# Reordered odd attention periods, gate sums one place later, and padding written one item later, in a conditioned attention and mixture-of-experts kernel

## The chip, the cores and the metric

The kernel runs on one core of a Trainium2 chip. The metric is the device time of one execution in microseconds (us), median of several runs; lower is better. The engines are TensorE (PE, with its weight loads PEld), VectorE (DVE), ScalarE (ACT), GpSimd (POOL) and SyncE (SP, which here issues DMAs only).

## The reference

Input x has 32 sequences of 64 tokens with 288 channels, which are 2048 tokens. A second input of 32 x 288 gives each sequence six vectors (shift, scale and gate for attention, the same for the experts).

```python
mod = silu(c) @ w_adaln + b_adaln                    # six 288-vectors per sequence
h = modulate(layernorm(x), sh_msa, sc_msa)
q, k, v = split(h @ w_qkv + b_qkv)                   # 16 heads of width 18
attn = softmax(q k^T / sqrt(18)); o = attn v
x = x + g_msa * (o @ w_proj + b_proj)
xf = modulate(layernorm(x), sh_mlp, sc_mlp)
gates over the 2 largest of 4 logits xf @ w_gate     # softmax over the two
moe = sum of gate * (gelu(xf @ w1[e] + b1[e]) @ w2[e] + b2[e])   # w1: 288 x 1152
return x + g_mlp * moe
```

All of it is float32 in and out.

## The kernel before, in words

The 2048 tokens are 16 tiles of 128 tokens (two sequences each), with the tokens on the partitions. The kernel has two phases. In the first, `period(t)` is run for t = 0 to 15 on each engine. In the second, the rows of the four experts are worked off in items of 256 rows.

**The periods.** Period t does the attention of tile t, and beside it the preparation of later tiles and the end of earlier ones. Two tiles share their projections, so periods come in pairs, even and odd, and u = t // 2 + 1 is the pair of tiles that is prepared. The work on PE comes in jobs: QK is a quarter of the projection of a pair to queries and keys (14 matmuls), T1 the transposes of a normalised tile, V the value projection of a tile (7 matmuls), OT the transposes of the attention output, PJ its projection back (7 matmuls). Float32 operands are split into a high and a low part: after T1 or OT, ACT copies the high part out of PSUM (`evict_x`, `evict_o`) and DVE computes the low part (`lo_of_x`, `lo_of_o`), and the matmuls that use the tile wait for both. Between the jobs PE does `scores(t)`, `max_scores(t+1)` (a bfloat16 copy of the scores, from which DVE's `neg_max` takes each row's maximum), `weigh_values(t)` (probabilities times values), and `move_max(t+1)`, after which DVE's `add_max` adds the maximum to the queries. `scores(t+1)` waits for it.

**What sets the order.** Nothing is scheduled at run time: each engine has its order written out by hand, and semaphores connect them. The jobs take turns in three PSUM banks (`JOBS`, `BANK`, in the order of `own_jobs`), and each waits until the job three places before it has been read (`wait_read`): after a T1 that is DVE's low part, after a V or QK it is ACT's copy, after a PJ it is DVE's residual. `max_scores(t+1)` also waits for the evicted QK jobs and for the exponential of tile t.

**POOL** normalises later tiles (`norm1`, two per even period, for T1 in the next odd period), computes the inverse spread of the second normalisation, and in odd periods sends the rows of two finished tiles to DRAM (`send_rows`, four indirect DMAs), once DVE's `route` has computed their places. In an even period it runs `norm1(t+4)`, `inverse_spread(t-1)`, `norm1(t+5)` in this order.

**The router.** DVE's `gate` multiplies a normalised tile with the four gate vectors and ACT's `sum_logits` sums the four products. `select(w)` ranks the logits of tiles 2w and 2w+1, ACT's `weigh_choice(w)` takes their exponential, PE's `count_places(w)` counts, and `route(w)` computes places. Window w is handled in period 2w+3, and the last after the periods.

**The items.** SP loads the rows of the next item into `xr` (`load_rows`), once the item before has been transposed and `keep_next` has read it, and their gates into `item_g`. PE runs the first layer (line 1405, 63 matmuls), the transposes of the next item's rows, and the second layer (line 1418, 54 matmuls). The weights of the next expert are loaded between items. Rows behind the last row of each expert are filled by five DMAs (`write_padding`), after which SP waits until they have landed. The rows of expert 0's first item are loaded early, while the periods still run, if enough of its rows are there.

Of the kernel before, what the change touches and what calls it, by code (L numbers as in the profile page):

```python
# [37 lines left out]
def adaln_moe_kernel(nc, x, cond, w_ada, b_ada, w_qkv, b_qkv, w_proj, b_proj, w_gate, w1, b1, w2, b2, out):  # L38
# [48 lines left out]
    with ctx:  # L87
# [215 lines left out]
        def own_jobs(t):  # L303

            jobs, even, u = [], t % 2 == 0, t // 2 + 1
            if u < NP:
                jobs.append(("QK", 4 * u + (0 if even else 3)))
            if t > 0:
                jobs.append(("PJ", t - 1))
            if even and u < NP:  # L310
                jobs += [("QK", 4 * u + 1), ("QK", 4 * u + 2)]
            if not even and u < NP:
                if u + 1 < NP:
                    jobs.append(("T1", 2 * u + 2))
                jobs.append(("V", 2 * u))
            jobs.append(("OT", t))
            if not even and u < NP:
                if u + 1 < NP:
                    jobs.append(("T1", 2 * u + 3))
                jobs.append(("V", 2 * u + 1))  # L320
# [54 lines left out]
        def _(sp):  # L375
# [80 lines left out]
            with sp.If(n_early >= IR):  # L456
                sp.dma_start(xr[:], rows_dram[0:IR, 0:XR].rearrange("(i p) c -> p i c", p=P)).then_inc(ld_rows, 16)
# [30 lines left out]
            sp.wait_ge(rows_sent, upto(NP))  # L488

            def write_padding():  # L490
                for e in range(E):
# [7 lines left out]
            with sp.If(end[0] < 2 * IR):  # L499
                write_padding()  # L500
            with sp.If(n_early < IR):
                load_rows(row_of(0))

            def late_padding(first):
                with sp.If(end[0] >= 2 * IR):
                    write_padding()

            def item(n):
# [3 lines left out]
                wait_apart(sp, y_gate, upto(IT * n))  # L512
                load_gates(row_of(n))

            def after_first(first):
                late_padding(first)
                next_w2(0)

            over_items(sp, counts, 0, item, after_first, lambda first: None, lambda first: next_w1(1))
# [150 lines left out]
        def _(act):  # L670
# [84 lines left out]
            for t in range(NT):  # L755
# [3 lines left out]
                if t == NT - 1:  # L759
                    w2_hi(0)  # L760
                first, *others = [job for job in own_jobs(t) if job[0] in evict]
                evict[first[0]](first[1])
                if select_period(chosen) == t:
                    weigh_choice(chosen)
                    chosen += 1
                for kind, n in others:
                    evict[kind](n)
                if t > 0:
                    sum_logits(t - 1)
# [40 lines left out]
        def _(dve):  # L810
# [227 lines left out]
            def period(t):  # L1038
# [3 lines left out]
                for w in chosen:  # L1042
                    select(w)
                if even and t + 1 < NT:
                    neg_max(t + 1)
                if t > 0:
                    residual(t - 1)
                normalise(t)
                if not even and t + 1 < NT:
                    neg_max(t + 1)  # L1050
# [400 lines left out]
```

## Time and profile before

| | |
|---|---|
| median of 3 runs | 581.94 us (580.16 to 582.96) |
| the profiled execution, its own time | 577.66 us |
| its span | 575.9 us |
| PE busy | 476.7 us (83%) |
| PE weight loads busy | 447.8 us (78%) |
| DVE busy | 335.2 us (58%) |
| ACT busy | 252.1 us (44%) |
| POOL busy | 198.3 us (34%) |
| scores of tile 0 begin | at 56.49 us |
| scores of tile 14 begin | at 242.02 us |
| first layer of the first item begins | at 286.35 us |

The span is the time between the first and the last instruction in the trace of one profiled execution; its own time has 1.8 us more around it. Positions in the trace are us from the span's start. Lines of the timeline give start, duration, engine, source line, operation, the tile written and read, shape and count, and in brackets the idle time ahead of it and what ended that.

### The profile page before, as it was taken

To read this page: it belongs to the slowest core of one execution; us is meant where nothing else is said; L and a number is where in the kernel's file an instruction comes from.
4 is the path that set the end of the run, shared out by engine and by line. 5 is a ranking of instruction groups with operands and counts; after the bars stand their busy time and mean duration, and the time that the engine had idled before them with its cause. 6 is when DMAs were issued, how large, how long until landed. Compare 5 with 4: busy or idle time off the path is not lost.

```text
span 575.9 us, 15444 instructions
## 1 busy us (share of the span) xinstructions
PE 476.7 (83%) x5568; PEld 447.8 (78%) x5568; DVE 335.2 (58%) x836; ACT 252.1 (44%) x576; POOL 198.3 (34%) x232
## 2 busy tenths in 40 slices
PE   0857979787979788873297998998999999999990
PEld 0137978787878787763196998997999999999990
DVE  5362476666757576877746555474674455544451
ACT  1014444444444444562265542774674444444440
POOL 6055033374544543034333232224333222223221
PEclk9958988798988889865589999997999999999996
DMA  8685103943523232354658152565222222232320
GB/s 285 219 185 115 45 2 102 298 111 112 126 95 84 94 83 96 84 202 162 213 189 317 37 178 84 169 198 173 73 61 77 72 83 87 85 87 79 87 73 7
DMA packets 36468, 71.00 MB, mean 123 GB/s; under 512 B 4203, under 2 KB 24813, under 8 KB 36410
## 3 DMA queue, kind: packets, MB, share of 16 engines
q1 hardware_dynamic: 28802, 47.94, 30.0%
q0 software_dynamic: 5872, 20.06, 9.6%
q10 hardware_dynamic: 1736, 2.23, 1.2%
q8 instruction: 36, 0.59, 0.4%
q14 instruction: 22, 0.18, 0.1%
HBM read 49.27 MB, written 21.68 MB: 123 GB/s over the span
## 4 chain that ended last, share of the span: by engine, by line
PE 63%; DVE 11%; issue 9%; DMA 6%; POOL 5%; SPq 2%; ACT 2%; DVEq 0%; POOLq 0%; ACTq 0%
PE ps L1418 20%; PE ps L1405 20%; PE ps L1180 12%; PE ps L1321 6%; POOL rows_scratch L599 2%; DMA w_ada_sb<-in_L_cond_b_adaln_dram 2%; PE ps L1205 2%; DVE y L961 1%; DMA rows_scratch<-pad_rows 1%; PE ps L1198 1%; DVE gated L970 1%; DVE y L959 1%; DMA xr<-rows_scratch 1%; PE ps L1284 1%; DMA rows_scratch<-y,places 1%
## 5 line engine op out<-in xcount | busy, mean ns | idle before, releaser
L1405 PE MATMUL ps<-xT,w1s 128*128 128x256 f32 (+1 forms) x1071 | 133.6, 287 | 9.6 <-issue 5.2
L1405 PEld LDWEIGHTS ps<-xT,w1s 128*128 128x128 f32 (+1 forms) x1071 | 131.8, 196 | 10.7 <-issue 5.9
L1418 PE MATMUL ps<-w2s,hs 128*128 128x288 f32 x918 | 127.5, 298 | 0.0
L1418 PEld LDWEIGHTS ps<-w2s,hs 128*128 128x128 f32 x918 | 123.3, 190 | 0.9 <-DVE hs L1131 0.6
L655 POOL DMA_INDIRECT out_dram<-y_out,item_to x34 | 40.0, 1175 | 167.1 <-DVE y_out L1150 152.6
L1131 DVE TENSOR_TENSOR hs<-h,hs 128x512 fp32r<-128x512 f32 (+1 forms) x85 | 52.5, 637 | 59.1 <-ACT hs L789 59.0
L1180 PE MATMUL ps<-h,wqk 128*128 128x256 f32 (+1 forms) x448 | 67.0, 307 | 16.7 <-DVE h L901 16.7
L1180 PEld LDWEIGHTS ps<-h,wqk 128*128 128x128 f32 (+1 forms) x448 | 62.0, 212 | 18.4 <-DVE ox L901 15.9
L788 ACT ACT_TABLE_LOAD x17 | 21.8, 1283 | 111.1 <-PE ps L1405 111.1
L599 POOL DMA_INDIRECT rows_scratch<-y,places x32 | 35.1, 1097 | 58.9 <-issue 58.9
L788 ACT ACTIVATE h<-ps 128x512 f32<-128x512 f32 (+1 forms) x85 | 47.6, 559 | 16.4 <-PE ps L1405 9.3
L649 POOL DMA_INDIRECT acc<-out_dram,next_w x34 | 41.5, 1221 | 27.6 <-issue 27.6
L789 ACT ACTIVATE hs<-ps 128x512 fp32r<-128x512 f32 (+1 forms) x85 | 47.6, 561 | 0.0
L1321 PEld LDWEIGHTS ps<-va,pT 64*64 64x64 f32 x1024 | 36.3, 152 | 8.2 <-issue 7.3
L1141 DVE TENSOR_TENSOR y_add<-ps,b_b 128x288 f32<-128x288 f32 x34 | 15.6, 457 | 46.5 <-PE ps L1418 46.4
L1321 PE MATMUL ps<-va,pT 64*64 64x19 f32 x1024 | 37.7, 221 | 5.4 <-issue 4.4
L723 ACT ACTIVATE gated<-gated 128x288 f32<-128x288 f32 x64 | 27.5, 431 | 23.4 <-DVE gated L970 23.3
L919 DVE TENSOR_REDUCE mpad<-ps 128x16 bf16<-128x1024 f32 x16 | 19.6, 1228 | 26.0 <-PE ps L1284 26.0
L587 POOL TENSOR_SCALAR rstd<-mv 128x1 f32<-128x1 f32 x16 | 3.7, 229 | 73.5 <-DVE mv L951 73.0
L1180 PE MATMUL ps<-wp,ox 128*128 128x288 f32 (+1 forms) x112 | 22.7, 351 | 7.1 <-DVE ox L901 7.1
L578 POOL TENSOR_SCALAR y<-x_sb,mv,rstd 128x288 f32<-128x288 f32 x14 | 19.3, 1378 | 20.6 <-DMA mods<-mods_scratch 20.3
L704 ACT ACTIVATE kT<-ps 128x512 f32<-128x512 f32 x16 | 9.6, 598 | 38.0 <-PE ps L1180 38.0
(178 smaller groups left out, 695.9 us busy)
## 6 DMA issues: line engine op xcount, KB each, us to landing
mods<-mods_scratch SPq DMA_DIRECT2D x16, 432.0 KB, 5.9
xr<-rows_scratch SPq DMA_DIRECT2D x18, 360.0 KB, 3.3
w_raw<-in_L_cond_w_dram SPq DMA_DIRECT2D x4, 1296.0 KB, 8.8
item_g<-rows_scratch SPq DMA_DIRECT2D x17, 288.0 KB, 4.3
mods<-mods_scratch SPq DMA_DIRECT2D x16, 288.0 KB, 6.2
w_raw<-in_L_cond_w_dram SPq DMA_DIRECT2D x4, 1152.0 KB
rows_scratch<-pad_rows SPq DMA_DIRECT2D x5, 648.0 KB, 6.9
x_sb<-in_x_dram SPq DMA_DIRECT2D x4, 576.0 KB, 15.2
```

The costliest lines, as they stand in the source:

```text
L599: nc.gpsimd.indirect_dma_start(rows_dram, bass.IndirectOffsetOnAxis(ap=places[:, choice, i, 0:1], axis=0), y2[:, i, :], None).then_inc(row ...
L649: nc.gpsimd.indirect_dma_start(acc[:, i, :], None, out_rows, bass.IndirectOffsetOnAxis(ap=next_w[:, i, E:E + 1].bitcast(I32), axis=0), bou ...
L655: nc.gpsimd.indirect_dma_start(out_rows, bass.IndirectOffsetOnAxis(ap=item_to[:, i:i + 1], axis=0), y_out[:, i, :], None, bounds_check=T - ...
L723: last = nc.scalar.activation(gated[:, e, :], gated[:, e, :], ACT.Copy, accum_out=logits[:, t % TPC, e:e + 1])
L788: nc.scalar.activation(h32[:, p % 2, 0:w], pair_slot(p), ACT.Gelu_apprx_tanh)
L789: nc.scalar.activation(hs[:, 0, 2 * p:2 * p + w // IR, :], pair_slot(p).rearrange("p (j t) -> p j t", t=IR), ACT.Gelu_apprx_tanh).then_inc ...
L919: V.tensor_reduce(mpad[:].rearrange("p g (i w) -> p g i w", w=HW)[:, :, :, HD], ps[:, 4:8, HG * N:2 * HG * N].rearrange("p i (g k) -> p g ...
L1131: V.tensor_tensor(lo, h32[:, p % 2, 0:w], hi, ALU.subtract).then_inc(h_ready, 1)
L1180: last = M(out_ap, stat(rows, a), mov(rows, b), start=(n == 0), stop=(n == len(PAIRS) - 1))
L1321: last = M(ps[rows, PV, VW * h:VW * (h + 1)], pT[rows, h % 4, h // 4, :], va[rows, t % TPC, h, :], start=True, stop=True)
L1405: last = M(unit_slot(j), w1s[e % 2][rows, a, j, :], xT[rows, b, :], start=(k == 0), stop=(k == len(PAIRS) - 1))
L1418: last = M(ps[:, 4 + i, 0:C], hs[:, a, j, rows], w2s[e % 2][:, b, j, :], start=(j == 0 and k == 0), stop=(j == HJ - 1 and k == 2))
```

## The change

In odd periods both T1 jobs and `max_scores(t+1)` go ahead of PJ and `weigh_values(t)`, and both V jobs ahead of OT. DVE's order follows: `neg_max` first, `select` behind `normalise`, `lo_of_o` ahead of `route`, `gate` last. ACT sums the gate products of tile t-2 behind its first eviction of period t (before: of t-1 at the end), and takes the exponential of `weigh_choice` just ahead of V(t+2), or of OT(t). In the item phase, SP waits for the last window's rows only ahead of `load_gates`, late padding comes behind item 1 instead of item 0, and the limits on row counts rise from 256 to 512 (early load) and from 512 to 768 (late padding).

```diff
@@ own_jobs(t)
+            if not even and u + 1 < NP:
+                jobs += [("T1", 2 * u + 2), ("T1", 2 * u + 3)]
             if t > 0:
                 jobs.append(("PJ", t - 1))
-            if even and u < NP:
-                jobs += [("QK", 4 * u + 1), ("QK", 4 * u + 2)]
-            if not even and u < NP:
-                if u + 1 < NP:
-                    jobs.append(("T1", 2 * u + 2))
-                jobs.append(("V", 2 * u))
+            if u < NP:
+                jobs += [("QK", 4 * u + 1), ("QK", 4 * u + 2)] if even else [("V", 2 * u), ("V", 2 * u + 1)]
             jobs.append(("OT", t))
-            if not even and u < NP:
-                if u + 1 < NP:
-                    jobs.append(("T1", 2 * u + 3))
-                jobs.append(("V", 2 * u + 1))
@@ SP
-            with sp.If(n_early >= IR):
+            with sp.If(n_early >= 2 * IR):
                 sp.dma_start(xr[:], ...)
-            sp.wait_ge(rows_sent, upto(NP))
             def write_padding():
+                sp.wait_ge(rows_sent, upto(NP))
-            with sp.If(end[0] < 2 * IR):
+            with sp.If(end[0] < 3 * IR):
                 write_padding()
-            with sp.If(n_early < IR):
+            with sp.If(n_early < 2 * IR):
+                sp.wait_ge(rows_sent, upto(NP))
                 load_rows(row_of(0))
             def late_padding(first):
-                with sp.If(end[0] >= 2 * IR):
+                with sp.If(end[0] >= 3 * IR):
                     write_padding()
                 wait_apart(sp, y_gate, upto(IT * n))
+                sp.wait_ge(rows_sent, upto(NP))
                 load_gates(row_of(n))
-            def after_first(first):
-                late_padding(first)
-                next_w2(0)
-            over_items(sp, counts, 0, item, after_first, lambda first: None, lambda first: next_w1(1))
+            over_items(sp, counts, 0, item, lambda first: next_w2(0), late_padding, lambda first: next_w1(1))
@@ ACT, for t in range(NT)
+                routed = select_period(chosen) == t
                 first, *others = [job for job in own_jobs(t) if job[0] in evict]
                 evict[first[0]](first[1])
-                if select_period(chosen) == t:
+                if t >= 2:
+                    sum_logits(t - 2)
+                for kind, n in others:
+                    if routed and (kind, n) in (("V", t + 2), ("OT", t)):
+                        weigh_choice(chosen)
+                        chosen, routed = chosen + 1, False
+                    evict[kind](n)
+                if routed:
                     weigh_choice(chosen)
                     chosen += 1
-                for kind, n in others:
-                    evict[kind](n)
-                if t > 0:
-                    sum_logits(t - 1)
+            sum_logits(NT - 2)
             sum_logits(NT - 1)
@@ DVE, period(t)
-                for w in chosen:
-                    select(w)
-                if even and t + 1 < NT:
+                if t + 1 < NT:
                     neg_max(t + 1)
+                if not even and u + 1 < NP:
+                    lo_of_x(2 * u + 2)
                 if t > 0:
                     residual(t - 1)
                 normalise(t)
-                if not even and t + 1 < NT:
-                    neg_max(t + 1)
-                    if u + 1 < NP:
-                        lo_of_x(2 * u + 2)
+                for w in chosen:
+                    select(w)
                 if t + 1 < NT:
                     add_max(t + 1)
+                if not even and u + 1 < NP:
+                    lo_of_x(2 * u + 3)
                 if t > 0:
                     norm2(t - 1)
-                    gate(t - 1)
+                lo_of_o(t)
                 for w in chosen:
                     route(w)
-                lo_of_o(t)
-                if not even and u + 1 < NP:
-                    lo_of_x(2 * u + 3)
+                if t > 0:
+                    gate(t - 1)
@@ PE, period(t), odd
                         job("QK", 4 * u + 3)
+                    if u + 1 < NP:
+                        job("T1", 2 * u + 2)
+                        job("T1", 2 * u + 3)
+                    if t + 1 < NT:
+                        max_scores(t + 1)
                     job("PJ", t - 1)
                     weigh_values(t)
                     if t + 1 < NT:
-                        max_scores(t + 1)
-                        if u + 1 < NP:
-                            job("T1", 2 * u + 2)
                         job("V", 2 * u)
                         move_max(t + 1)
+                        job("V", 2 * u + 1)
                 job("OT", t)
                 ...
-                if not even and u < NP:
-                    if u + 1 < NP:
-                        job("T1", 2 * u + 3)
-                    job("V", 2 * u + 1)
```

## Rows read from the trace of the kernel before

**Rows 1.** The waits view: who waited for whom, total us, times, longest.

```profile
PE ps L1180 <- DVE h L901: 16.7, 7, 3.4
PE ps L1205 <- DMA xr<-rows_scratch: 3.6, 1, 3.6
```

**Rows 2.** Timeline of PE: first QK job in periods 6 and 12.

```profile
137.50 1.78 PE L1180 MATMUL ps<-h,wqk 128*128 128x256 f32 x11 [3.14 <-DVE h L901]
221.42 1.91 PE L1180 MATMUL ps<-h,wqk 128*128 128x256 f32 x14 [2.52 <-DVE h L901]
```

**Rows 3.** Timeline of PE in period 9: V(10) and V(11).

```profile
184.52 2.03 PE L1180 MATMUL ps<-wv,h 128*128 128x288 f32 x7
187.37 1.18 PE L1180 MATMUL ps<-wv,h 128*128 128x288 f32 x7
```

**Rows 4.** Timeline of DVE in period 9, select to the end of route.

```profile
180.38 0.19 DVE L982 TENSOR_TENSOR r_gt<-logits 128x32 f32<-128x32 f32 x1 [1.25 <-ACT gated L723]
...
181.73 0.46 DVE L945 TENSOR_TENSOR pj<-ps,mods 128x288 f32<-128x288 f32 x1
...
183.66 0.26 DVE L935 RECIPROCAL rden<-ps 128x16 f32<-128x16 f32 x1 [0.27 <-PE ps L1321]
...
184.55 1.22 DVE L919 TENSOR_REDUCE mpad<-ps 128x16 bf16<-128x1024 f32 x1
185.69 0.41 DVE L899 TENSOR_TENSOR h<-ps,h 128x256 fp32r<-128x256 f32 x1
...
186.82 0.69 DVE L927 TENSOR_TENSOR qT<-qT,ps 128x512 f32<-128x512 f32 x1 [0.42 <-PE ps L1294]
...
188.62 1.36 DVE L970 TENSOR_TENSOR gated<-gate_w,y 128x1152 f32<-128x1152 f32 x1
189.90 0.16 DVE L999 TENSOR_TENSOR r_pos<-ps,count 128x8 f32<-128x8 f32 x1
...
191.26 0.16 DVE L1017 COPY y<-token_i 128x8 int32<-128x8 int32 x1
```

**Rows 5.** Timeline of POOL: first indirect DMA of window 3, end of norm1(15).

```profile
192.21 1.11 POOL L599 DMA_INDIRECT rows_scratch<-y,places  x1 [7.36 <-issue]
...
205.18 1.25 POOL L581 COPY y<-y 128x64 f32<-128x64 f32 x1
```

**Rows 6.** Timeline: end of route(0) on DVE, end of norm1(9) on POOL.

```profile
108.07 0.16 DVE L1017 COPY y<-token_i 128x8 int32<-128x8 int32 x1
...
124.80 0.24 POOL L581 COPY y<-y 128x64 f32<-128x64 f32 x1
```

**Rows 7.** Timeline: an indirect DMA's issue beside a long DVE subtraction.

```profile
286.32 2.86 DVE L1036 TENSOR_TENSOR w2s<-w_raw,w2s 128x2592 fp32r<-128x2592 f32 x1
...
287.03 2.99 POOL L599 DMA_INDIRECT rows_scratch<-y,places  x1 [0.30 <-issue]
```

**Rows 8.** Timeline, periods 14 and 15: scores and next maximum, an ACT copy, rows of window 6.

```profile
242.02 1.06 PE L1307 MATMUL ps<-qT,kT 32*64 32x64 f32 x64
246.31 0.38 PE L1284 MATMUL ps<-kTb,qTb 32*64 32x64 bf16 x32 [3.23 <-ACT pT L736]
...
258.04 2.35 ACT L680 ACTIVATE w2s<-w_raw 128x2592 fp32r<-128x2592 f32 x1
...
267.56 1.09 POOL L599 DMA_INDIRECT rows_scratch<-y,places  x1 [4.59 <-issue]
```

**Rows 9.** Timeline, items 0 and 1: SP's padding and row load, DVE's reading, PE.

```profile
296.43 5.78 SPq L494 DMA_DIRECT2D rows_scratch<-pad_rows  x5
...
306.36 0.17 DVE L1121 COPY next_w<-xr 128x16 f32<-128x16 f32 x1
...
309.97 0.38 SPq L481 DMA_DIRECT2D xr<-rows_scratch  x1
...
316.47 0.69 PE L1205 MATMUL ps<-ident,xr 128*128 128x128 f32 x2 [3.58 <-DMA xr<-rows_scratch]
...
317.66 8.25 PE L1418 MATMUL ps<-w2s,hs 128*128 128x288 f32 x54
```

**Rows 10.** The chain that ended last: the second layer of a later item.

```profile
333.90 7.16 PE ps L1418 x54
```

## The prediction

> **What bounds the kernel now.** I read the page first, then the waits, the chain that ended last, and the timeline of each engine over one pair of periods, over the end of the periods and over the first items. PE is busy 83% of the span. Its largest wait for another engine in the periods is one kind: the first QK job of an even period waits for the low part of the second T1 tile, 16.7 us in 7 places [rows 1]. Two of them are shown [rows 2]. Six periods lie between them and take 221.42 - 137.50 = 83.9 us, so a pair takes 28.0. The reason for the wait is DVE's order: that low part is the last thing in the odd period, behind gate, route and lo_of_o [rows 4]. From 286.35 us on PE hardly waits, with one exception, 3.6 us for the rows of item 2 [rows 1, 9]. POOL is busy a third of the time, but its order matters below.
>
> **Odd periods, PE side.** Call x the start of the second T1 job. The wait at QK goes, as the low part of that tile is needed now by V(2u+1) of the same period (three jobs behind it in the banks). So what is late next? I lay the new odd period out with the durations of the rows. T1 takes 0.5, max_scores 0.5, so neg_max begins at x+1.1. From there DVE has neg_max 1.2, the low part of the first tile 0.7, residual 1.7, normalise 0.9, select 1.35, add_max 0.7, the low part of the second tile 0.7 [rows 4]: 7.2 us of work that ends at x+8.3. PE gets through PJ 1.2, weigh_values 2.0, V(2u) 1.2 [rows 3] and move_max 0.4 by about x+5.8. V(2u+1) therefore waits 2.5 us, which takes the place of the wait removed. Behind it V 1.2, OT 0.5, ACT's copy 0.7, lo_of_o 0.7 and route 1.5 (189.90 to 191.42 [rows 4]) put the end of route(w) at x+13.0.
>
> **Odd periods, POOL side.** The next T1(2u+3) needs norm1 of its tile, and POOL does that last: four indirect DMAs after route(w), norm1, inverse_spread, norm1. From the end of route(3) to the end of norm1(15) are 206.43 - 191.42 = 15.0 us [rows 4, 5]. Before, that tile was needed some ten us later. Now PE wants it about 3.5 us into the odd period. PE alone would be there after 24.9 us (scores 1.1, QK 1.9 and T1 0.5 behind an even period of 11.3 from x+10.1), but POOL only after 13.0 + 15.0. So the pairs are set by a loop over route, POOL and T1 of 28 us, against 28.0 now, and PE waits a second time, 3 us at T1.
>
> Two things change the loop. First, the gate product stands directly behind route now. An indirect DMA that was issued beside a long DVE subtraction of two SBUF operands took 2.99 us and ended with it, where most take 0.97 [rows 7]. The first DMA begins 0.8 us after route [rows 4, 5] and a gate takes 1.36, so +0.5; on the other side gate no longer stands where norm1's last copy took 1.25 in place of 0.24 [rows 5], up to -1.0, of which I take -0.7. POOL's part is 14.8. The Trainium skill ("SBUF — State Buffer", section "SBUF: two separate sides") says that a DVE operation with two SBUF inputs and a GpSimd operation that reads SBUF exclude each other for the whole instruction; by that rule the gate of the even period, which still falls into the second norm1, would hold it up in full, the -0.7 would be 0, and three loops would be 2.1 us longer.
>
> Second, the clock. The same seven matmuls took 2.03 us at the lower granted clock and 1.18 at the higher [rows 3], and both waits of the new loop are followed by work that sets the loop (PJ and weigh_values; V and OT). Never slow is +0, always slow 0.9 + 1.3 = +2.2 (0.4 of it hidden behind residual); in the present pair, too, about two stretches are slow. I take +0.8, so route ends at x+13.8 and the loop is 28.6.
>
> The start: the first two odd periods have no row window in flight, their gain (QK 0.8 us earlier) is about spent by the waits for V(5) and V(7), and T1(7) begins at 95.1, from scores(3) at 91.7 as before and 3.4 behind. Then 95.1 + 13.8 is the end of route(0), 108.9 (now 108.2 [rows 6]). In this period POOL also does the inverse spread of the last tiles: 125.04 - 108.23 = 16.8 us [rows 6], less 0.2, so T1(9) starts at 125.5. Three loops of 28.6 give T1(15) at 211.3, and QK of period 12 comes at x+11.95 = 223.3, against 221.42 [rows 2]: **+1.9**. Between the ends it is -4.4 (loop 27.3, start 1.5 us earlier) to +9 (loop 30.2).
>
> **Periods 12 to 15.** In period 13 max_scores(14) waits for the eviction of QK(31), 1.2 us that PJ covered before: **+1.0**. In period 14 max_scores(15) needs the exponential of tile 14, which stood behind the gate sums: 4.3 us from the start of scores(14), 3.23 of them wait [rows 8]. With the sums later it is 2.2: **-2.1**, kept up to scores(15). In period 15 the only eviction is OT(15), so sum_logits(13) stands behind it, and select(6) cannot start before it. ACT: sum_logits(12), softmax(15), the 2.35 us copy of w2 [rows 8]; DVE: the low part of w1 (2.6), residual 1.7, normalise 0.9, which end at 18.1 from scores(14); then OT 0.7, copy 0.6, sums 1.8, select 1.35, norm2 1.05, lo_of_o 0.7, route 1.5 end at 25.9, and the first DMA of window 6 is at 26.7. Now it is at 267.56 - 242.02 = 25.5 [rows 8]. So from scores(14) on it is **+1.2**, with the -2.1 in it; norm2(15), the last gate, select(7) and the first item follow this DMA as before. With the +1.0 of period 13, +2.2 (+1 to +4). Counted at nothing: the earlier lo_of_o in even periods (PJ waited 0.4 us for it, and the loop now has the slack) and the moved exponential (0.2 us in ACT's slack).
>
> **The items.** Expert 0 gets 1010 rows, 744 of them in the first six windows (counted from the reference's inputs), so the early load and the late padding both happen, as before. Padding blocked SP from 296.43 on, so the load for item 2 went out at 309.97 although DVE had read the tile at 306.5 [rows 9]. Behind the change item 1's step comes first: load at about 307.1, landing 3.3 to 5 later, by 312.1, where PE is at 312.9. The wait of 3.58 goes, and of the slow stretch behind it 8.25 - 7.16 [rows 9, 10], say 0.9: **-4.5** (-1 to -4.7). The padding, 12 us, now runs from 308.5 to 320.5 and blocks only the load for item 3, which cannot go before 323.7 in any case. w2 for expert 1 comes 12 us earlier and is not needed for three items. The load of item 1's rows, no longer behind the last rows, is hidden by a first layer of 10 us.
>
> **Sum.** +1.9 + 2.2 - 4.5 = -0.4, against the profiled execution's 577.66 us (span 575.9 and 1.8 around it): 577.3. That execution lies 4.3 below the median of the runs shown, so in terms of the median it is 581.5. Below 0.5%, 2.9 us, a measurement of this kernel tells little from no change.
>
> **Rivals.**
> (a) The waits vanish without a successor: POOL runs free of DVE and PE stays at the higher clock. Loop 13.0 + 14.3 = 27.3, QK of period 12 at -4.4, the end +1.7, items -4.5: -7.2, 574.7. For it: the base durations are those of rows. Against: two waits of 2.5 to 3 us per pair, and the present wait of 3.4 us was followed by the lower clock. It covers all that ends below -2.9. 0.32.
> (b) Slower: the loop over POOL with the lower clock in it. T1(2u+3) waits for POOL more than 4 us in each of the periods 5, 7, 9 and 11, because its four DMAs stand ahead of two norm1. It decides as soon as route plus POOL is over 29.5: with 30.0, and the start at 126.5, QK of period 12 comes 7 us later; with +2.7 and -4.5 that is +5.2, 587.1. For it: the loop has no slack, every us of DVE between T1 and route counts. 0.19.
> (c) The padding moves its cost: rows of item 2 stand behind w2 or the scatter, and the items gain 1 in place of 4.5: +3.1, 585.0. Against: w2 is issued some 10 us ahead. 0.07.
> (d) The change doesn't do what it says, the early load falls away under the higher limit: rows of item 0 would be loaded after 292, against 256, some +14, 596. The counts speak against it. 0.02.
>
> **How the numbers follow.** Forecast 0.40, no change within 0.5%. Faster 0.32 is (a), slower 0.28 is (b), (c) and (d). The range takes in most of (a) and (b): 575.0 to 588.0; the forecast's own is 579 to 584.4.
>
> **What would show it.** Right: the wait of QK on the low part is gone in even periods, T1(9) to T1(15) begin right behind the last copy of norm1, 28 to 29 us apart; V(2u+1) waits for the low part of its tile; select(6) is released by ACT's sums; the 3.6 us wait for xr is gone. Wrong: T1 jobs that find their tile ready, which means that POOL does not close the loop and (a) holds; or T1(15) behind 214, which is (b).

## The result and the profile after

The kernel before took 582.41 us (median of 20 runs on the chip of this comparison), the changed kernel 584.36 us (median of 20), ratio 1.0078 with a 95% interval of 1.0041 to 1.0114. It is slower by 0.8%, where no change within 0.5% was forecast. Single executions of the kernel before spread by some 1.3% to either side (574.68 to 589.86), and all ratios here leave out the executions that are more than 1.5% above the fastest of their kernel (by this rule eight of before and two of the changed kernel), which is why this one stands above the quotient of the two medians, 1.0033. In the profiled execution the span is 584.8 us (before 575.9), its own time 586.63 us. That is 2.3 us above its kernel's median, and the profile of before is 4.8 us below this median of before, so the two spans lie further apart than the two kernels do.

The start of every stage tells where the 8.9 us of the two spans lie:

| stage begins | before | after | difference |
|---|---|---|---|
| scores(0) | 56.49 | 57.96 | +1.5 |
| first QK job of period 12 | 221.42 | 237.83 | +16.4 |
| scores(14) | 242.02 | 257.99 | +16.0 |
| first layer of the first item | 286.35 | 303.60 | +17.3 |
| end of the span | 575.9 | 584.8 | +8.9 |

So the periods lost 15.8 us (the other 1.5 us arise ahead of scores(0), before the new order begins), and the items gave 8.4 back. Of the loss 14.9 us lie between scores(0) and the QK job of period 12, in the pairs. Waits view of the changed kernel: who waited for whom, total us, times, longest.

```profile
PE ps L1200 <- POOL y L572: 22.1, 7, 5.1
PE ps L1263 <- DVE r_sel L988: 16.2, 2, 12.5
PE ps L1175 <- DVE h L897: 12.7, 7, 3.2
```

Of the 16.7 us of QK's waits for the low part [rows 1], 1.5 lie ahead of scores(0), in QK jobs before the periods, and have stayed; the six in even periods are gone. In their place T1 waits for norm1 (the first line), and V(2u+1) for the low part of its tile (the third, with the 1.5 us of before the periods in it). The second line is the wait for `select(6)` and `select(7)`, of which the longer one was there before, with 10.8 us. Timeline of PE in period 7 of the changed kernel (start, duration, engine, line, operation, tiles, shape and count, in brackets the idle time ahead and what ended it):

```profile
159.94 0.53 PE L1200 MATMUL ps<-ident,y 128*128 128x128 f32 x2 [4.11 <-POOL y L572]
...
161.02 2.05 PE L1175 MATMUL ps<-wp,ox 128*128 128x288 f32 x7
163.00 3.61 PE L1316 MATMUL ps<-va,pT 64*64 64x19 f32 x64
166.53 2.05 PE L1175 MATMUL ps<-wv,h 128*128 128x288 f32 x7
168.38 0.65 PE L1289 MATMUL ps<-ident_b,mpad 128*128 128x128 bf16 x4
170.44 2.05 PE L1175 MATMUL ps<-wv,h 128*128 128x288 f32 x7 [1.41 <-DVE h L897]
172.29 0.63 PE L1200 MATMUL ps<-ident,o_sb 128*128 128x128 f32 x2
```

T1(11) starts at 159.94 behind a wait of 4.11 us for POOL, and everything behind it is slow: the seven matmuls of PJ and of both V jobs take 2.05 us, which is near the longer one (2.03) of the two durations in [rows 3], and `weigh_values` (line 1316) takes 3.61. DVE's `normalise` has to wait for it, as DVE's timeline shows:

```profile
166.65 0.26 DVE L931 RECIPROCAL rden<-ps 128x16 f32<-128x16 f32 x1 [1.81 <-PE ps L1316]
```

Then the windows view of the same kernel, PE alone: stretch and length, busy time and count, granted clock, DMA share, GB/s.

```profile
128.00:142.00 14.00, 12.17 (x140) 0.50 0.42 95
160.00:173.00 13.00, 11.59 (x129) 0.50 0.39 93
191.00:205.00 14.00, 12.24 (x142) 0.50 0.25 54
```

Behind each of the three T1 jobs the granted clock is 0.50, which is 1.2 GHz, for PE's whole part of the leg to route, up to the matmuls that count places. The timelines of DVE and then of POOL, in the same period and the next:

```profile
175.86 0.17 DVE L1013 COPY y<-token_i 128x8 int32<-128x8 int32 x1
175.93 1.35 DVE L966 TENSOR_TENSOR gated<-gate_w,y 128x1152 f32<-128x1152 f32 x1
```

```profile
176.81 1.46 POOL L590 DMA_INDIRECT rows_scratch<-y,places  x1 [10.51 <-issue]
...
184.46 0.80 POOL L571 TENSOR_TENSOR y<-y,mods 128x288 f32<-128x288 f32 x1
...
189.12 1.79 POOL L571 TENSOR_TENSOR y<-y,mods 128x288 f32<-128x288 f32 x1
190.97 0.24 POOL L572 COPY y<-y 128x64 f32<-128x64 f32 x1
```

Route ends at 176.03, 16.1 us behind T1(11). POOL needs 15.2 us from there to the end of norm1(13) at 191.21, and T1(13) starts at 191.35, 15.3 behind route. The next one starts at 222.89, the one before period 7's was at 128.41: 94.48 / 3 = 31.5 us per pair, against 28.0 before. PE's timeline at T1(9), T1(13) and T1(15):

```profile
128.41 0.66 PE L1200 MATMUL ps<-ident,y 128*128 128x128 f32 x2 [5.11 <-POOL y L572]
...
191.35 0.66 PE L1200 MATMUL ps<-ident,y 128*128 128x128 f32 x2 [4.34 <-POOL y L572]
...
222.89 0.66 PE L1200 MATMUL ps<-ident,y 128*128 128x128 f32 x2 [3.30 <-POOL y L572]
```

The chain that ended last says the same in shares of the span: POOL has 12% now and "issue", the time in which nothing that the profile shows held the engine, 13%. Three pieces of that, 10.5 us each, lie ahead of the first DMA of windows 1, 2 and 3, where the chain passes through POOL while it waits for route. First the chain's shares by engine, then three of its longest pieces (start, duration, what), in the changed kernel:

```profile
PE 63%; issue 13%; POOL 12%; DVE 5%; DMA 3%; ACT 1%; SPq 0%; DVEq 0%; POOLq 0%; ACTq 0%
```

```profile
134.92 10.50 issue
166.31 10.50 issue
197.86 10.50 issue
```

The timelines of PE (three waits of the later periods, and the first items) and then of SP (a row load and the padding), in the changed kernel:

```profile
251.59 0.38 PE L1279 MATMUL ps<-kTb,qTb 32*64 32x64 bf16 x32 [1.17 <-ACT qTb L696]
...
260.25 0.38 PE L1279 MATMUL ps<-kTb,qTb 32*64 32x64 bf16 x32 [1.21 <-ACT pT L727]
...
281.33 0.18 PE L1263 MATMUL ps<-r_sel,before 128*128 128x4 bf16 x1 [3.68 <-DVE r_sel L988]
...
303.60 9.07 PE L1399 MATMUL ps<-xT,w1s 128*128 128x256 f32 x63 [4.36 <-DVE xT L1111]
...
320.33 7.52 PE L1399 MATMUL ps<-xT,w1s 128*128 128x256 f32 x63
...
328.27 7.79 PE L1412 MATMUL ps<-w2s,hs 128*128 128x288 f32 x54
335.89 7.52 PE L1399 MATMUL ps<-xT,w1s 128*128 128x256 f32 x63
```

```profile
323.25 0.37 SPq L475 DMA_DIRECT2D xr<-rows_scratch  x1
...
325.14 6.28 SPq L487 DMA_DIRECT2D rows_scratch<-pad_rows  x5
```

The load of item 2's rows goes out at 323.25, and the padding behind it at 325.14. No transposes of rows wait for `xr` any more, where before they waited 3.58 us [rows 9].

### The profile page after: what moved, and what is told of

Its sections match the earlier page's. It is cut to its first block, busy times and chain, and to the rows that moved or that the text cites. A ratio compares the mean times of both kernels' runs of the same rounds, so it can differ in the third digit from the quotient of the medians.

```text
span 584.8 us, 15444 instructions
## 1 busy us (share of the span) xinstructions
PE 482.9 (83%) x5568; PEld 450.1 (77%) x5568; DVE 334.8 (57%) x836; ACT 251.0 (43%) x576; POOL 199.6 (34%) x232
## 4 chain that ended last, share of the span: by engine, by line
PE 63%; issue 13%; POOL 12%; DVE 5%; DMA 3%; ACT 1%; SPq 0%; DVEq 0%; POOLq 0%; ACTq 0%
PE ps L1399 22%; PE ps L1412 21%; PE ps L1175 9%; POOL rows_scratch L590 4%; PE ps L1316 4%; POOL y L569 3%; PE ps L1200 2%; POOL y L571 2%; DMA w_ada_sb<-in_L_cond_b_adaln_dram 2%; PE ps L1193 2%; POOL y L570 1%; PE ps L1302 1%; PE ps L1201 1%; DMA mods<-mods_scratch 1%; ACT gated L714 1%
## 5 line engine op out<-in xcount | busy, mean ns | idle before, releaser
L1399 PE MATMUL ps<-xT,w1s 128*128 128x256 f32 (+1 forms) x1071 | 131.0, 283 | 8.9 <-issue 4.5
L1399 PEld LDWEIGHTS ps<-xT,w1s 128*128 128x128 f32 (+1 forms) x1071 | 129.3, 193 | 9.8 <-issue 5.0
L1175 PE MATMUL ps<-h,wqk 128*128 128x256 f32 (+1 forms) x448 | 65.4, 302 | 1.5 <-DVE h L897 1.5
L1175 PEld LDWEIGHTS ps<-h,wqk 128*128 128x128 f32 (+1 forms) x448 | 60.4, 206 | 3.1 <-issue 1.9
L590 POOL DMA_INDIRECT rows_scratch<-y,places x32 | 36.8, 1150 | 72.9 <-issue 72.9
L784 ACT ACTIVATE h<-ps 128x512 f32<-128x512 f32 (+1 forms) x85 | 47.6, 560 | 15.3 <-PE ps L1399 7.5
L1316 PEld LDWEIGHTS ps<-va,pT 64*64 64x64 f32 x1024 | 39.8, 165 | 3.0 <-issue 2.0
L1316 PE MATMUL ps<-va,pT 64*64 64x19 f32 x1024 | 41.4, 230 | 0.0
L1175 PE MATMUL ps<-wv,h 128*128 128x288 f32 (+1 forms) x112 | 26.6, 397 | 11.9 <-DVE h L897 11.2
L1175 PEld LDWEIGHTS ps<-wv,h 128*128 128x128 f32 (+1 forms) x112 | 22.0, 265 | 14.0 <-DVE h L897 13.0
L671 ACT ACTIVATE va<-ps 128x288 f32<-128x288 f32 x16 | 6.6, 412 | 60.4 <-PE ps L1175 60.4
```

The lines of the kernel that those rows point to most:

```text
L590: nc.gpsimd.indirect_dma_start(rows_dram, bass.IndirectOffsetOnAxis(ap=places[:, choice, i, 0:1], axis=0), y2[:, i, :], None).then_inc(row ...
L784: nc.scalar.activation(h32[:, p % 2, 0:w], pair_slot(p), ACT.Gelu_apprx_tanh)
L1175: last = M(out_ap, stat(rows, a), mov(rows, b), start=(n == 0), stop=(n == len(PAIRS) - 1))
L1316: last = M(ps[rows, PV, VW * h:VW * (h + 1)], pT[rows, h % 4, h // 4, :], va[rows, t % TPC, h, :], start=True, stop=True)
L1399: last = M(unit_slot(j), w1s[e % 2][rows, a, j, :], xT[rows, b, :], start=(k == 0), stop=(k == len(PAIRS) - 1))
```

## The experiments

Theory A, after the result: the loop over route, POOL's four DMAs, two `norm1` and T1 sets the pairs, as in the prediction, and the granted clock behind the waits makes it longer. Theory B: the new order of PE, DVE and ACT costs by itself, and POOL is only late with it. Theory C: the loss is in the SP part. The first four kernels tell them apart. They ran on one chip with 23 runs of before, median 578.58 us.

**The periods alone.** SP's item part is put back as it was before, the rest is the changed kernel.

```diff
-            with sp.If(n_early >= 2 * IR):
+            with sp.If(n_early >= IR):
...
-            with sp.If(end[0] < 3 * IR):
+            with sp.If(end[0] < 2 * IR):
...
-            over_items(sp, counts, 0, item, lambda first: next_w2(0), late_padding, lambda first: next_w1(1))
+            over_items(sp, counts, 0, item, after_first, lambda first: None, lambda first: next_w1(1))
```

> The change to the periods alone (PE, DVE and ACT orders), SP's item part as before. Theory L (the change closes a loop route -> four indirect DMAs and two norm1 on POOL -> T1(2u+3), and the stretch from T1 to route runs at the lower clock): T1(9), T1(11), T1(13), T1(15) lie 31 to 32 us apart as in the changed kernel (31.4), the first item's first layer begins 12 to 17 us later than before, and the ratio to before is 1.015 to 1.025 (+9 to +15 us). Rival R (the item part brings nothing or costs; the periods are only some 4 us slower): ratio 1.005 to 1.010, as the whole change.

Measured: 590.78 us, ratio 1.0264 (1.0201 to 1.0327), a little more than expected. Its T1(9) to T1(15) start at 126.65, 158.16, 189.29 and 220.72, 31.4 us apart. The whole loss is in the new order of the periods; C is out.

**The items alone.** The kernel before with SP's item part of the change.

```diff
-            with sp.If(n_early >= IR):
+            with sp.If(n_early >= 2 * IR):
...
-            def after_first(first):
-                late_padding(first)
-                next_w2(0)
-
-            over_items(sp, counts, 0, item, after_first, lambda first: None, lambda first: next_w1(1))
+            over_items(sp, counts, 0, item, lambda first: next_w2(0), late_padding, lambda first: next_w1(1))
```

> SP's item part alone, periods as before. Theory L: the 3.6 us wait for item 2's rows goes, 4.5 to 8 us faster than before, ratio 0.986 to 0.993. Rival R: no difference, 0.997 to 1.003, and the rows of item 2 are waited for elsewhere.

Measured: 578.43 us, ratio 0.9966 (0.9910 to 1.0023). The interval holds no change, so the gain that was expected isn't shown by it. In its profile the time from the first layer to the end is 283.5 us (295.54 to 579.0), against 289.5 in the profile before; but from scores(0) to the first layer it took 6.6 us longer than before in that execution, with nothing changed in the periods. This spread hides a gain of a few us.

**POOL sends later.** The changed kernel, but POOL sends a window's rows one period later, behind both `norm1`, so that the four DMAs are out of the loop.

```diff
-                if select_period(sent) < t or (select_period(sent) == t and t % 2 == 1):
+                if select_period(sent) < t:
```

> The whole change, and POOL sends the rows of window w one period later, in the even period behind both norm1 (one condition changed; same work). Theory L: T1 finds its tile ready, the waits of PE for POOL (22.1 us in 7 places) go, pairs come down from 31.4 to 26 to 27.5 us, and the kernel is 12 to 20 us faster than the changed one, ratio to before 0.97 to 0.985. Rival W (the wait of V(2u+1) for its low part is enough to keep the lower clock and the long pair): pairs of 29 to 31, under 6 us faster than the changed kernel.

Measured: 558.65 us, ratio 0.9721 (0.9660 to 0.9782). T1 finds its tile ready, and PE's next long wait is V(2u+1). PE in period 7, then a line of the waits view:

```profile
145.99 0.38 PE L1200 MATMUL ps<-ident,y 128*128 128x128 f32 x2
...
147.30 1.19 PE L1175 MATMUL ps<-wp,ox 128*128 128x288 f32 x7
148.42 2.04 PE L1316 MATMUL ps<-va,pT 64*64 64x19 f32 x64
...
154.88 1.72 PE L1175 MATMUL ps<-wv,h 128*128 128x288 f32 x7 [3.05 <-DVE h L897]
```

```profile
PE ps L1175 <- DVE h L897: 19.1, 7, 3.1
```

The order of PE, DVE and ACT is the same as in the changed kernel, and the time is 2.8% under that of before: B is out, and A's loop is shown. The second T1 jobs start at 119.36, 145.99, 171.25 and 197.56, 26.1 us apart. Taking the four DMAs off the path freed 5.4 us per pair. That is not the price of the four issues alone: with T1's wait the low clock behind it went too (PJ takes 1.19 us here, `weigh_values` 2.04), and the pairs now end at another limit.

**T1's wait filled.** The changed kernel with 18 float32 matmuls of the identity into T1's own bank ahead of T1(9), (11), (13) and (15), so that PE is busy while it waits for POOL. Nothing reads their result.

```diff
+                if t % 2 == 1 and t >= 9:
+                    for _ in range(FILL):
+                        M(ps[:, BANK["T1", t], 0:P], ident[:], ident[:], start=True, stop=True)
```

> The whole change, and ahead of T1(9), (11), (13), (15) PE runs 18 matmuls of the identity with itself into the bank that T1 fills next (they give nothing to the result), about 4 us at the higher clock, inside its wait for POOL. Theory C (the lower clock behind the wait lengthens T1 to route by some 3 us): the stretch behind T1 keeps the higher clock, weigh_values takes 2.0 in place of 3.6, the distance of the T1 jobs falls from 31.4 to 28 to 29, 6 to 10 us less in all. Rival P (POOL and DVE work set the loop, the clock is hidden): 31 us stay, or more by the added matmuls.

Measured: 578.93 us, ratio 1.0038 (1.0000 to 1.0075), against 1.0078 for the changed kernel in the comparison above and 1.0168 in a later batch (below). Neither ran beside it, so the ratios leave open how much the fill is worth in the whole; the distance of the T1 jobs tells it. PE in period 7 (the end of the added matmuls first) and the windows view of that stretch (here all engines: PE, PEld, DVE, ACT and POOL busy, then the granted clock):

```profile
158.81 1.73 PE L1212 MATMUL ps<-ident 128*128 128x128 f32 x14
160.37 0.38 PE L1200 MATMUL ps<-ident,y 128*128 128x128 f32 x2
...
161.09 1.20 PE L1175 MATMUL ps<-wp,ox 128*128 128x288 f32 x7
162.22 2.04 PE L1320 MATMUL ps<-va,pT 64*64 64x19 f32 x64
164.19 1.18 PE L1175 MATMUL ps<-wv,h 128*128 128x288 f32 x7
...
168.35 1.19 PE L1175 MATMUL ps<-wv,h 128*128 128x288 f32 x7 [2.74 <-DVE h L897]
```

```profile
160.00:174.00 14.00, 11.26 (x215) 10.41 (x214) 11.00 (x39) 3.45 (x10) 1.67 (x5) 0.88 0.36 77
```

This is the cleanest number for the clock, as period 7 is the one of the four in which PE kept the higher clock up to OT. From T1(11) to the end of route are 12.4 us here (160.37 to 172.77) and 16.1 in the changed kernel: the low clock costs 3.7 us of that leg. V(2u+1) starts 8.0 us behind T1 here and 10.5 there; V takes 0.8 less, and from OT to the end of route are 0.35 less. POOL's leg is the same, 15.2 us (172.77 to 187.94). Only part of the 3.7 comes back, 31.5 to 29.5 us per pair on average (T1 at 130.67, 160.37, 189.24 and 219.27), where 28 to 29 were expected. The fill overran the arrival of the tile by 1.3 us in each of the three loops, as at T1(13), which starts at 189.24 although norm1 had ended at 187.94. And in periods 5, 9 and 11 the legs to route took 13.3, 13.6 and 13.1 us: there V(2u+1), which still waits 2.74 us for DVE, took 1.62 to 2.05 us behind that wait, where it took 1.19 in period 7. So filling T1's wait alone leaves the other wait, and the low clock behind it.

The second batch ran with 11 runs of before, median 580.40 us.

**Sums ahead of OT(15).** The kernel that sends later, with ACT's `sum_logits(13)` ahead of the eviction of OT(15) in period 15.

```diff
+                if t == NT - 1:
+                    sum_logits(t - 2)
                 evict[first[0]](first[1])
-                if t >= 2:
+                if 2 <= t < NT - 1:
                     sum_logits(t - 2)
```

> The kernel with POOL's rows sent one period later (the run before it, 0.972 of before), and in period 15 ACT sums the gate products of tile 13 ahead of the eviction of OT(15) in place of behind it. Theory T (in period 15 select(6) waits for the sums behind that eviction; PE showed 3.68 us for it): select(6) is free, PJ(15) begins about 3 us earlier, and if the end of the periods hangs on it the kernel is 1.5 to 3 us faster than the one with the rows alone moved. Rival: the last window's chain (norm2(15), gate, sums, select(7)) hides it, 0 to 0.5 us.

Measured: 557.26 us, ratio 0.9681 (0.9612 to 0.9751), against 0.9721 without it. The wait of 3.68 us for `select(6)` is down to 0.26, and OT(15) waits 3.3 us for its input, where it waited 1.8. The difference of 0.4% lies within the intervals: the place of the sums isn't shown to be worth anything.

**Both low parts together.** The kernel that sends later, with DVE's `lo_of_x(2u+3)` directly behind `lo_of_x(2u+2)`.

```diff
                     lo_of_x(2 * u + 2)
+                    lo_of_x(2 * u + 3)
...
-                if not even and u + 1 < NP:
-                    lo_of_x(2 * u + 3)
```

> The kernel with POOL's rows sent one period later, and on DVE the low part of the second T1 tile directly behind that of the first, ahead of residual, normalise, select and add_max. Theory V (what is left of the long odd period is V(2u+1) waiting for that low part, 19.1 us in 7 places): the waits fall under 5 us in all, pairs from 26.2 to 24 to 25.5 us, 4 to 9 us faster than the one with the rows alone moved. Rival A: add_max and with it scores(t+1) move back by 0.7 and OT waits for normalise; under 2 us.

Measured: 547.28 us, ratio 0.9510 (0.9441 to 0.9578), which is more than the 4 to 9 us expected. The scores of the odd periods start 23.9 us apart (113.64, 137.50, 161.36, 185.24). The waits of V on the low part are gone, and the one of QK ahead of the periods is left; OT now waits for its input, 7.0 us in 8 places (waits view):

```profile
PE ps L1199 <- DVE o_sb L935: 7.0, 8, 1.8
...
PE ps L1174 <- DVE h L897: 1.5, 1, 1.5
```

**POOL sends later, in the kernel before.** The same one line of POOL, in the kernel before.

```diff
-                if select_period(sent) < t or (select_period(sent) == t and t % 2 == 1):
+                if select_period(sent) < t:
```

> The kernel before, with only POOL's rows sent one period later. Theory L (before, POOL was off the path of most pairs: T1 found its tile ready, QK waited for DVE): 0 to 4 us faster, the gain in period 4 where the inverse spread of the last tiles stands behind the DMAs and in period 15; pairs from period 6 on stay at 27.5 to 28.5. Rival B (POOL was the bound before as well, and the changed order had no part in the gain of 2.8%): 10 us or more faster.

Measured: 585.16 us, ratio 1.0169 (1.0086 to 1.0252): slower, where a gain of up to 4 us or nothing was expected (by the medians alone 1.0082). In that kernel PE waits for DVE at the end of the odd period. The next period's first `norm1` no longer stands behind route and the DMAs, and now falls exactly there: `norm1(12)` starts 6.8 us ahead of the first QK job of period 8, where in the profile before it started 4.2 us behind it. The timelines of DVE and of POOL, and the waits view:

```profile
167.52 1.87 DVE L970 TENSOR_TENSOR gated<-gate_w,y 128x1152 f32<-128x1152 f32 x1
```

```profile
165.95 1.34 POOL L578 TENSOR_SCALAR y<-x_sb,mv,rstd 128x288 f32<-128x288 f32 x1 [3.78 <-DMA rows_scratch<-y,places]
...
168.25 1.78 POOL L580 TENSOR_TENSOR y<-y,mods 128x288 f32<-128x288 f32 x1
```

```profile
PE ps L1180 <- DVE h L901: 25.0, 7, 4.8
```

The gate product takes 1.87 us beside POOL's multiplications, where it takes 1.36 alone [rows 4], and QK's wait on the low part grows from 16.7 [rows 1] to 25.0 us. Its first QK jobs of the even periods start 29.15 us apart (143.11 to 230.57), against 28.0. So sending later isn't a gain by itself: of the two orders it pays only in the new one, where POOL closes the loop. How much of the added wait is the longer gate and how much the clock behind the wait was not separated.

**The old item part in the kernel that sends later.** The whole edit of "The periods alone" in the kernel that sends later; its last line:

```diff
-            over_items(sp, counts, 0, item, lambda first: next_w2(0), late_padding, lambda first: next_w1(1))
+            over_items(sp, counts, 0, item, after_first, lambda first: None, lambda first: next_w1(1))
```

> The changed periods with POOL's rows sent one period later, but SP's item part as before the change. Against the same kernel with the new item part (0.972 of before). Theory I (the item part saves the 3.6 us wait for item 2's rows and the slow stretch behind it): 3.5 to 6 us slower, ratio to before 0.978 to 0.983. Rival: within 1 us of it.

Measured: 565.16 us, ratio 0.9818 (0.9751 to 0.9885), against 0.9721: the item part is worth about 1.0%, 5.5 us. The two intervals touch, and they come from two batches, but the profiles say the same: both kernels begin the first layer at the same time (272.91 and 272.89), and from there to the end are 290.1 us here and 283.8 with the new item part. PE waits twice for rows (its timeline):

```profile
285.72 0.66 PE L1203 MATMUL ps<-ident,xr 128*128 128x128 f32 x2 [2.81 <-DMA xr<-rows_scratch]
...
304.90 0.43 PE L1203 MATMUL ps<-ident,xr 128*128 128x128 f32 x2 [1.76 <-DMA xr<-rows_scratch]
```

The third batch ran with 15 runs of before, median 578.26 us.

**All three.** The changed kernel with the three edits of the sums, the low parts and POOL.

```diff
-                if select_period(sent) < t or (select_period(sent) == t and t % 2 == 1):
+                if select_period(sent) < t:
...
+                if t == NT - 1:
+                    sum_logits(t - 2)
...
+                    lo_of_x(2 * u + 3)
...
```

> The changed kernel with all three edits: POOL's rows one period later, both low parts of T1 together on DVE, and in period 15 the sums ahead of OT's eviction. The first two alone gave 0.951 of before, the third 0.4% on the kernel without the second. If they add, 0.945 to 0.949; if the last window's chain hides the third, 0.949 to 0.953.

Measured: 543.59 us, ratio 0.9423 (0.9355 to 0.9490), the fastest version here and a little under the 0.945 expected. Its margin to the kernel without the moved sums (0.9510, in another batch) lies within the intervals.

**The changed kernel again.** Without an edit, to stand beside the other two of this batch.

> The changed kernel as it is, on the same chip as the two beside it: 1.004 to 1.012 of before, T1(9) to T1(15) 31 to 32 us apart again.

Measured: 585.90 us, ratio 1.0168 (1.0122 to 1.0214), more than expected and above the first interval, which ends at 1.0114. Its T1 jobs start 31.1 us apart (125.45 to 218.80), so the loop is the same. The periods alone, +2.6%, and the item part, -1.0% as measured in the kernel that sends later, come to 1.016. The sign of the result is sure, its size lies between 0.8 and 1.7% (by the medians alone 0.3 and 1.3%); why the two comparisons differ by 0.9% stays open.

**Both low parts together, POOL as changed.** The edit of the low parts alone in the changed kernel.

```diff
                     lo_of_x(2 * u + 2)
+                    lo_of_x(2 * u + 3)
...
-                if not even and u + 1 < NP:
-                    lo_of_x(2 * u + 3)
```

> The changed kernel with both low parts of T1 together on DVE, POOL's order as changed. Theory L (the loop from T1 over DVE's route and POOL sets the pairs): V(2u+1) no longer waits, but route comes earlier only by what V and OT gain, at most the 1.4 us of that wait, so the T1 jobs stay 30 to 31.4 us apart, 2 to 6 us faster than the changed kernel, PE still waits for POOL in each odd period. Rival V (the wait for the low part was the bound, POOL second to it): 25 to 27 us pairs, 12 us or more faster, as with POOL's rows moved.

Measured: 574.12 us, ratio 0.9937 (0.9885 to 0.9988), 2.3% or 11.8 us under the changed kernel in the same batch. That is far more than the 2 to 6 us of theory L and close to the 12 of rival V. The trace decides for L all the same: T1 jobs start at 121.39, 151.24, 180.49 and 210.36, 29.7 us apart, and PE still waits for POOL (waits view):

```profile
PE ps L1199 <- POOL y L572: 24.5, 7, 5.1
```

V(2u+1) stands between T1 and route, so its wait is a link of the loop, and without it the loop is shorter; but POOL still closes it. In the two profiles the three loops give 4.4 us (93.4 to 89.0), and 4.0 come from before the first loop: from scores(0) to T1(9) are 65.4 us in place of 69.2, as the two waits of V there, in periods 1 and 3, are gone. This second part is what the expectation left out. The edit is worth 2.3% with POOL in the loop (1.0168 to 0.9937) and 2.2% without it (0.9721 to 0.9510). POOL's line is worth 4.4% in the one case (1.0168 to 0.9721) and 4.3% in the other (0.9937 to 0.9510). All but the first of these set kernels of different batches side by side, each ratio with an interval of 0.5 to 0.7% to either side, and with the first comparison's 1.0078 the 4.4 would be 3.6. Within that the two costs add up.

## Why the prediction was wrong

It forecast 581.5 us and no change; the kernel became slower, in the way of rival (b): T1(15) at 222.89 lies behind 214, the sign that the prediction named for it.

**The steps that held.** QK's wait on the low part is gone in all six even periods (the prediction counted seven places; the seventh lies ahead of the periods). V(2u+1) waits for the low part of its tile, and T1 for `norm1`, so POOL closes the loop: the kernel that sends later shows it by 5.4 us per pair. DVE's chain from T1 to V(2u+1), 8.3 us at the higher clock, was 8.0 with the wait filled. The leg of route without any low clock was put at 13.0 and measured 12.4, in the one leg that had none. `max_scores(14)` waits 1.17 us, forecast 1.2; `max_scores(15)` starts 2.3 us behind scores(14), forecast 2.2; `select(6)` is late behind ACT's sums, and the first DMA of window 6 comes at 285.23, 27.2 us behind scores(14), forecast 26.7. The 3.6 us wait for `xr` is gone.

**The step that failed: the clock in the loop.** The prediction took +0.8 for it and set +2.2 as its end, from PJ (0.9) and V and OT (1.3). It measured +3.7, as the leg of period 7 with T1's wait filled shows (16.1 us against 12.4). The 0.9 holds PJ alone: `weigh_values`, which the prediction names beside it, had no price for the lower level, and it is the longest job of the leg. It takes 3.61 us against 2.04, and `normalise` waits for it. PJ's 0.85, these 1.6 and the transposes ahead of them (0.4), less 0.3 that DVE's residual hides, make the 2.5 us by which V(2u+1) starts later; V's 0.8 and OT to route 0.35 are the rest of the 3.7. The price stood in the trace of before, in the last two periods, but the prediction didn't use it. PE of the kernel before, periods 14 and 15, each time behind a wait:

```profile
247.75 3.55 PE L1321 MATMUL ps<-va,pT 64*64 64x19 f32 x64
258.24 3.61 PE L1321 MATMUL ps<-va,pT 64*64 64x19 f32 x64
```

Of the miss of 2.9 us these unpriced jobs are 1.5. The other 1.4 are the +0.8 itself, a value between never and always slow: the windows show 0.50 behind T1 without a break, in three loops of three, so the upper end was the case.

**A smaller one: POOL.** Its leg was put at 14.8 and measured 15.3. The first DMA beside the gate took 1.46 us, so the +0.5 was right (the DMA of [rows 7] did not end with the subtraction, as the prediction reads it, but 0.84 us behind it; the sum doesn't use that). The -0.7 from the gate of the even period wasn't right: that gate now runs beside the second `norm1`, whose last multiplication took 1.79 us where the same one of the first `norm1` took 0.80. DVE's timeline at that gate:

```profile
188.37 1.89 DVE L966 TENSOR_TENSOR gated<-gate_w,y 128x1152 f32<-128x1152 f32 x1
```

The Trainium skill ("SBUF — State Buffer", section "SBUF: two separate sides") says that a DVE operation with two SBUF inputs and a GpSimd operation that reads SBUF exclude each other; these rows agree with it, and the prediction had priced it and set it aside.

**The sum again.** Loop 28.6 was 31.5: 16.1 and 15.3 in place of 13.8 and 14.8 (the 2.9 of the clock, less 0.6 by which the leg at the higher clock was shorter than its 13.0, and POOL's 0.5). Three loops are 8.7 us. T1(9) was forecast at 125.5 and came at 128.41, 1.5 of that from ahead of the periods. From T1(15) to the QK job of period 12 were 14.9 us in place of 12.0, the same low clock a fourth time. Together 14.5, which is 237.83 against 223.3. Rival (b) named 29.5 as its point of decision and 30.0 as its loop; the measured loop is past both. Its +5.2 us are a ratio of 1.009, between the two that were measured, 1.0078 and 1.0168. It was given 0.19 with an argument that should have weighed more: where the loop has no slack, every term in it that is uncertain upwards counts three or four times.

**The other terms.** From the QK job of period 12 to the first item +0.8, forecast +2.2 in periods 12 to 15. The +1.2 from scores(14) on was right, but the +1.0 of period 13 was not: the wait of 1.17 us is there, yet scores(14) begins 20.16 us behind the QK job of period 12 and began 20.60 behind it before. V(14) ran its seven matmuls in 2.05 us there, at the lower clock, and now in 1.19, which pays for most of the wait. The items -8.4 in the profile, forecast -4.5 with -4.7 as its end: item 1 gave 4.9 as forecast (3.58 of wait and the slow stretch behind it), but item 0 was 2.2 us shorter too (16.73 against 18.95), and the rest of the items 1.2. These 3.4 us are not shown to be the change's: of item 0's 2.2 us, 1.2 are its first layer (9.07 against 10.26), and that took 9.26 with the old item part too, in the kernel with the periods alone. In ratios the part is worth 1.0%, 5.5 us. This kept the result from being worse: without it the periods alone are at 1.0264.

## What to carry to other kernels

A reorder that asks for a tile earlier closes a loop through everything that makes that tile: lay out the whole loop, and read what an engine does between the last event it waits for and the tile (here four DMA issues that could stand one period later; moving them gave 5.4 us per pair). Price the clock by the whole leg behind a wait, with the durations of all its jobs at the lower level, the long chains of small matmuls first. And check an edit in the order that it is meant for: the one line on POOL made the new order some 4% faster and the old one some 1 to 2% slower.

## What the runs showed of the hardware

The granted clock stood at 0.50 (1.2 GHz) through whole stretches of 13 to 14 us behind waits of 4.1 to 5.1 us of PE, and PE was busy for 11.6 to 12.2 us of them. With the wait filled by matmuls that nobody reads the stretch behind T1 was granted 0.88 in period 7 and the leg to route was 3.7 us shorter. Matmuls without any use were worth 2 us per pair. The Trainium skill ("TensorE: Matmul & The Clock Gate", section "HAM oscillation — how this bites in real kernels") describes a loop that starts each turn at the slow clock since each turn holds a wait; here the loop has that form, with POOL in the place of the DMA.

Where DVE's gate, a product of two SBUF operands, and POOL's work fall together, both sides take longer: the gate 1.87 us in place of 1.36, POOL's multiplication 1.78 in place of 0.80, the issue of an indirect DMA 1.46 in place of 0.97.
